# Opening of a fused attention and expert kernel: the norm, transposes and gate logits issued batch by batch, batch 0's operand split moved to VectorE, five unused matmuls ahead

### What is the reference?

```python
xn = layernorm(x)                         # (8, 512, 128)
K, Q, V = split(xn @ W_KQV.T)             # 16 heads of 8
Q, K = rope(Q), rope(K)
probs = softmax(causal(Q @ K.T / sqrt(8)))
s = (probs @ V) @ W_O.T
t = xn * rsqrt(mean(xn * xn) + eps) * norm_scale
logits = t @ gate_w + gate_b              # (4096, 8)
top_v, top_i = top_k(logits, 2)           # weights: softmax(top_v)
y = sum over the two experts of w_e * (swiglu(t @ w1_e + b1_e) @ w2_e + b2_e)
out = x + s * silu(xn + y)
```

### What was edited?

The opening becomes events of the timeline. Each batch's norm, transposes, copy, store and logits get steps of their own, so that TensorE takes logits of one batch beside the norm of another; the bank of the logits and of the ranks, and the three banks of the transposes, are others. The rope of batch 0 stands between norms, and its `sum`, `rest` and `low` run on VectorE, the last two inside the routing. A few tensor-scalar operations become tensor-tensor operations with a broadcast constant, two of GpSimd's four fills of the operand stacks wait for the last normed row, the store of the transposes follows the stack loads, the load of the expert weights moves from the end of the opening to step 5 of batch 0, and batch 0's key-by-query scores rather than its query-by-key scores wait for the routing. Five matmuls whose product nothing reads are put ahead on TensorE.

```diff
-CUT_BY_DVE = (2,)
+CUT_BY_DVE = (0, 2)
...
+    for b in range(B):
+        put(-2, 2 * b, "norm", b)
+        put(-2, 2 * b, "T", b)
+        put(-2, 2 * b + 1, "xnT", b)
+        put(-2, 2 * b + 1, "xnout", b)
+        put(-2, 2 * b + 3, "logits", b)
+        put(-2, 24, "xnTout", b)
+    for c in range(2):
+        put(-2, 5 + 2 * c, "Q", (0, c))
+        put(-2, 12 + 2 * c, "rope", (0, c))
+    put(-2, 1, "gate", 0)
+    for name, k in (("sum", 16), ("hi", 16), ("rest", 20), ("mid", 21), ("low", 21), ("parts", 22)):
+        put(-2, k, name, 0)
+    for half in range(2):
+        put(-2, 23, "stack", (0, half))
+    put(-2, 16, "ms", 0)
+    put(-2, 19, "rr", 0)
+    put(-2, 20, "rank", 0)
+    put(-2, 20, "route", 0)
+    put(-2, 22, "rowt", 0)
+    put(-2, 22, "clear", 0)
+    put(-2, 22, "e2", 0)
+    put(0, 2, "pvzero", 0)
+    put(0, 5, "wload", 0)
...
-        for c in range(2):
-            put(i, q0 + 2 * c, "Q", (b, c))
-        apart = (4, 7, 8, 11, 12) if i >= 0 else (4, 5, 7, 8, 10)
-        for name, k in zip(("sum", "hi", "rest", "mid", "low"), apart):
-            put(i, q0 + k, name, b)
-        put(i, 24 if b == 1 else q0 + 11 if b == 0 else q0 + 15, "parts", b)
-        put(i, 25 if b == 1 else q0 + 12 if b == 0 else q0 + 17, "stack", (b, 0))
-        put(i, 39 if b > 1 else 26 if b == 1 else q0 + 13, "stack", (b, 1))
+        if b > 0:
+            for c in range(2):
+                put(i, q0 + 2 * c, "Q", (b, c))
+                put(i, q0 + 2 * c, "rope", (b, c))
+            apart = (4, 7, 8, 11, 12) if i >= 0 else (4, 5, 7, 8, 10)
+            for name, k in zip(("sum", "hi", "rest", "mid", "low"), apart):
+                put(i, q0 + k, name, b)
+            put(i, 24 if b == 1 else q0 + 15, "parts", b)
+            put(i, 25 if b == 1 else q0 + 17, "stack", (b, 0))
+            put(i, 39 if b > 1 else 26, "stack", (b, 1))
...
-    put(-2, 5, "logits", 0)
-    put(-2, 6, "rank", 0)
-    put(-2, 6, "route", 0)
-    put(-2, 39, "wload", 0)
-    put(-2, 12, "rowt", 0)
-    put(-2, 12, "clear", 0)
-    put(-2, 14, "e2", 0)
...
+WARM_UP = 5
...
-        LOGIT_BANK, RANK_BANK = S_BANK
+        T_BANKS, LOGIT_BANK, RANK_BANK = (0, 2, 3), PV_BANK, 1
...
-            for b in range(B):
-                sp.wait_ge(rows_ready, NQ * (b + 1))
-                sp.dma_start(xn_rows[b], xall[:, NQ * b:NQ * (b + 1), :]).then_inc(xn_out, 16)
-            for b in range(B):
-                sp.wait_ge(xnT_copied, b + 1)
-                sp.dma_start(xnT_d[:, b * S:(b + 1) * S], xnT[:, b * S:(b + 1) * S]).then_inc(xnT_out, 16)
-
             for i, k, events in steps():
                 for name, a in events:
-                    if name == "xv":
+                    if name == "xnout":
+                        sp.wait_ge(rows_ready, NQ * (a + 1))
+                        sp.dma_start(xn_rows[a], xall[:, NQ * a:NQ * (a + 1), :]).then_inc(xn_out, 16)
+                    elif name == "xnTout":
+                        sp.wait_ge(xnT_copied, a + 1)
+                        sp.dma_start(xnT_d[:, a * S:(a + 1) * S], xnT[:, a * S:(a + 1) * S]).then_inc(xnT_out, 16)
...
-            for par in range(2):
-                nc.gpsimd.memset(ks[par][:, :, :].bitcast(F32), BF16_ONES).then_inc(stacks_made[par], 1)
-                nc.gpsimd.memset(qs[par][:, :, :].bitcast(F32), 0.0).then_inc(stacks_made[par], 1)
+            nc.gpsimd.memset(ks[0][:, :, :].bitcast(F32), BF16_ONES).then_inc(stacks_made[0], 1)
+            nc.gpsimd.memset(qs[0][:, :, :].bitcast(F32), 0.0).then_inc(stacks_made[0], 1)
...
+                        pool.wait_ge(rows_ready, NT)
+                        nc.gpsimd.memset(ks[1][:, :, :].bitcast(F32), BF16_ONES).then_inc(stacks_made[1], 1)
+                        nc.gpsimd.memset(qs[1][:, :, :].bitcast(F32), 0.0).then_inc(stacks_made[1], 1)
...
-            for b in range(B):
-                act.wait_ge(xnT_ready, b + 1)
-                nc.scalar.copy(xnT[:, b * S:(b + 1) * S], bank[:, b % 4, :]).then_inc(xnT_copied, 1)
-                if b == 3:
-                    act.wait_ge(r_dve, R_MS)
-                    nc.scalar.activation(sq[:, :], va[:, :], ACT.Sqrt).then_inc(sq_done, 1)
 
...
+                    if name == "xnT":
+                        act.wait_ge(xnT_ready, a + 1)
+                        nc.scalar.copy(xnT[:, a * S:(a + 1) * S], bank[:, T_BANKS[a % 3], :]).then_inc(xnT_copied, 1)
+                    elif name == "ms":
+                        act.wait_ge(r_dve, R_MS)
+                        nc.scalar.activation(sq[:, :], va[:, :], ACT.Sqrt).then_inc(sq_done, 1)
+                    elif name == "oc":
...
-            link(v.tensor_scalar(va[:, :], mv[:, :, 1], EPS, None, ALU.add))
+            dve.wait_ge(consts_made, CONSTS)
+            link(v.tensor_tensor(va[:, :], mv[:, :, 1], eps[:, :].to_broadcast([P, NT]), ALU.add))
...
-                link(v.tensor_scalar(rt[:, :], rt[:, :], -0.5, 1.5, ALU.mult, ALU.add))
+                link(v.scalar_tensor_tensor(rt[:, :], rt[:, :], -0.5, three_halves[:, :].to_broadcast([P, NT]), ALU.mult, ALU.add))
...
-            link(v.tensor_tensor(rt[:, :], rs[:, :], rs[:, :], ALU.mult))
-            link(v.tensor_tensor(rt[:, :], rt[:, :], mv[:, :, 1], ALU.mult))
-            link(v.tensor_scalar(va[:, :], rt[:, :], EPS, None, ALU.add))
-            assert n_r[0] == R_MS
-            for t in range(NT):
-                v.tensor_scalar(xall[:, t, :], xall[:, t, :], mv[:, t, 0:1], rs[:, t:t + 1],
-                                ALU.subtract, ALU.mult).then_inc(rows_ready, 1)
-
-            v.memset(bank[:, PV_BANK, :], 0.0).then_inc(pv_zeroed, 1)
-
-            dve.wait_ge(small_in, 16 * SMALL_LOADS)
-            link(v.tensor_scalar(gate[:, :], gate[:, :], scale[:, 0:1], None, ALU.mult))
-            assert n_r[0] == R_GATE
-            rsqrt(rr[:, :], 2)
-            assert n_r[0] == R_RR
...
-                dve.wait_ge(logits_ready, 1)
-                dve.wait_ge(consts_made, CONSTS)
+                dve.wait_ge(logits_ready, B)
                 link(v.tensor_tensor(te(lg), te(bank[:, LOGIT_BANK, 0:NE]), over_e(rr[:, :]), ALU.mult))
                 link(v.tensor_tensor(te(lg), te(lg), over_t(gate_b[:, :]), ALU.add))
                 top(v1, oh1)
+                cut(nc.vector, dve, "rest", 0)
                 link(v.scalar_tensor_tensor(te(lg), te(oh1), MASKED, te(lg), ALU.mult, ALU.add))
                 top(v2, oh2)
+                cut(nc.vector, dve, "low", 0)
...
+                    elif name == "norm":
+                        for t in range(NQ * a, NQ * (a + 1)):
+                            v.tensor_scalar(xall[:, t, :], xall[:, t, :], mv[:, t, 0:1], rs[:, t:t + 1],
+                                            ALU.subtract, ALU.mult).then_inc(rows_ready, 1)
+                    elif name == "gate":
+                        dve.wait_ge(small_in, 16 * SMALL_LOADS)
+                        link(v.tensor_tensor(gate[:, :], gate[:, :], scale[:, :].to_broadcast([P, E]), ALU.mult))
+                        assert n_r[0] == R_GATE
+                    elif name == "ms":
+
+                        link(v.tensor_tensor(rt[:, :], rs[:, :], rs[:, :], ALU.mult))
+                        link(v.tensor_tensor(rt[:, :], rt[:, :], mv[:, :, 1], ALU.mult))
+                        link(v.tensor_tensor(va[:, :], rt[:, :], eps[:, :].to_broadcast([P, NT]), ALU.add))
+                        assert n_r[0] == R_MS
+                    elif name == "rr":
+                        rsqrt(rr[:, :], 2)
+                        assert n_r[0] == R_RR
+                    elif name == "pvzero":
+                        v.memset(bank[:, PV_BANK, :], 0.0).then_inc(pv_zeroed, 1)
...
-            for b in range(B):
-                pe.wait_ge(rows_ready, NQ * (b + 1))
-                if b >= 4:
-                    pe.wait_ge(xnT_copied, b - 3)
-                for t in range(NQ):
-                    ins = nc.tensor.transpose(bank[:, b % 4, P * t:P * (t + 1)], xall[:, NQ * b + t, :], ident[:, :])
-                ins.then_inc(xnT_ready, 1)
+            pe.wait_ge(zeroed, 1)
+            pe.wait_ge(r_dve, 1)
+            for n in range(WARM_UP):
+                nc.tensor.matmul(bank[:, T_BANKS[0], :], ident[:, :], zero[:, 0:512], start=True, stop=True)
...
+                if b == 0 and k == 0:
+                    pe.wait_ge(routed, 1)
...
-                if b == 0 and k == 0:
-
-                    pe.wait_ge(routed, 1)
...
-                    if name == "logits":
-                        pe.wait_ge(xnT_copied, B)
+                    if name == "T":
+                        pe.wait_ge(rows_ready, NQ * (a + 1))
+                        atleast(pe, xnT_copied, a - 2)
+                        for t in range(NQ):
+                            ins = nc.tensor.transpose(bank[:, T_BANKS[a % 3], P * t:P * (t + 1)], xall[:, NQ * a + t, :], ident[:, :])
+                        ins.then_inc(xnT_ready, 1)
+                    elif name == "logits":
```

(34 more changed lines are left out.)

### Where does the old version spend its time?

How to read it: one execution, slowest core, us unless ns; L and a number is a source line. 1 busy time by engine, 2 the same in 40 slices (tenths; PEclk the granted TensorE clock), 3 DMA queues, 4 the chain that set the end, 5 groups by cost and what they waited for, 6 DMA issues and landing times.

```text
span 576.4 us, 11759 instructions
## 1 busy us (share of the span) xinstructions
PE 459.6 (80%) x3606; PEld 294.0 (51%) x3658; DVE 488.9 (85%) x1775; ACT 353.3 (61%) x679; POOL 393.6 (68%) x511
## 2 busy tenths in 40 slices
PE   0380575786799899989999899989999886877875
PEld 0270111433376576666676667656676654434432
DVE  6948698699679989999899989998999986898672
ACT  0236010455576777787877777688877854556871
POOL 9341777777356977598667866698578857777750
PEclk9985655799899999999999999999999999999996
DMA  8966937515431264215621354116421365465661
GB/s 253 360 209 112 210 129 162 149 46 136 122 76 49 58 142 94 65 31 121 123 66 48 85 114 104 51 28 149 111 60 30 92 104 139 121 157 135 179 175 48
DMA packets 71945, 66.89 MB, mean 116 GB/s; under 512 B 9627, under 2 KB 63643, under 8 KB 69787
## 3 DMA queue, kind: packets, MB, share of 16 engines
q1 hardware_dynamic: 67787, 57.74, 40.2%
q0 software_dynamic: 4096, 8.40, 5.5%
HBM read 37.65 MB, written 28.45 MB: 115 GB/s over the span
## 4 chain that ended last, share of the span: by engine, by line
DVE 46%; PE 21%; POOL 14%; issue 9%; DMA 6%; ACT 2%; SPq 1%; DVEq 0%; POOLq 0%
DVE bank L803 16%; POOL sorted_d L558 11%; DVE lin L871 6%; PE bank L1030 6%; DVE glu L867 4%; DMA xall<-xn_d 4%; DVE lin L881 3%; DVE rowmax L803 3%; PE bank L1102 3%; PE bank L992 2%; PE bank L1080 2%; PE bank L1004 2%; PE bank L1090 1%; DVE xall L725 1%; PE bank L963 1%
## 5 line engine op out<-in xcount | busy, mean ns | idle before, releaser
L803 DVE CUSTOM_DVE_ANT_0 bank<-bank,mask 128x512 f32<-128x512 f32 (+3 forms) x512 | 239.8, 512 | 41.2 <-PE bank L992 40.1
L608 ACT ACTIVATE probs<-bank 128x512 f32<-128x512 f32 x320 | 187.6, 603 | 87.7 <-PE bank L973 65.0
L992 PE MATMUL bank<-ks,qs 96*128 96x512 bf16 (+3 forms) x512 | 133.2, 324 | 50.5 <-DVE rowmax L803 29.7
L546 POOL TENSOR_SCALAR lin<-lin,xall 128x128 f32<-128x128 f32 x144 | 90.8, 640 | 76.0 <-DVE lin L871 76.0
L963 PE MATMUL bank<-qs,ks 128*128 128x384 bf16 (+3 forms) x460 | 103.3, 295 | 3.8 <-ACT probs L608 2.2
L992 PEld LDWEIGHTS bank<-ks,qs 96*128 96x128 bf16 x512 | 44.2, 101 | 102.5 <-DVE rowmax L803 66.7
L1030 PE MATMUL bank<-probs,vs 128*16 128x512 f32 (+3 forms) x1024 | 85.2, 453 | 2.3 <-ACT probs L608 0.7
L558 POOL DMA_INDIRECT sorted_d<-xall,index x64 | 64.0, 1001 | 32.7 <-issue 19.1
L803 DVE DVE_READ_ACCUMULATOR2_ANT rowmax<- 128x1 f32 x512 | 71.2, 139 | 0.0
L669 ACT COPY xall<-weights 128x840 f32 x72 | 64.2, 892 | 4.4 <-issue 3.8
L963 PEld LDWEIGHTS bank<-qs,ks 128*128 128x128 bf16 x512 | 47.4, 99 | 34.9 <-issue 4.1
(11 more groups left out here) (157 smaller groups left out, 708.7 us busy)
## 6 DMA issues: line engine op xcount, KB each, us to landing
parts_d<-parts SPq DMA_DIRECT2D x16, 384.0 KB, 4.5
ks<-parts_d SPq DMA_DIRECT2D x96, 64.0 KB
sorted_d<-probs SPq DMA_DIRECT2D x4, 1152.0 KB, 8.5
xs<-sorted_d SPq DMA_DIRECT2D x72, 64.0 KB, 2.5
y_d<-slot SPq DMA_DIRECT2D x72, 64.0 KB, 1.5
xall<-in_x SPq DMA_DIRECT2D x16, 256.0 KB, 4.7
xp<-xnT_d SPq DMA_DIRECT2D x14, 256.0 KB, 2.9
qs<-parts_d SPq DMA_DIRECT2D x16, 192.0 KB
```

Of the source, the lines that this page charges most:

```text
L546: nc.gpsimd.tensor_scalar(lin[:, a % HBUF, at], lin[:, a % HBUF, at], chosen[:, a % WBUF, LIN_B + c:LIN_B + c + 1], None, ALU.add).then_in ...
L608: nc.scalar.activation(dst, src, ACT.Exp, scale=float(DH) ** -0.5).then_inc(exp_done, 1)
L803: ins = v.tensor_tensor_reduce(out=scores, in0=scores, in1=mask[:, S - w:S], scale=1.0, scalar=LEAST, op0=ALU.add, op1=ALU.max, accum_out= ...
L992: ins = nc.tensor.matmul(out[:, col:col + w], qs[par][0:MROW, h, P * qt:P * (qt + 1)], ks[par][0:MROW, h, 0:w], start=True, stop=True, ski ...
```

### What were the times without the change?

| what | us |
|---|---|
| median of 3 runs (573.12 to 578.58) | 577.48 |
| profiled execution, its own time | 578.22 |
| span of its trace | 576.4 |
| DVE busy in the span | 488.9 (85%) |
| PE busy in the span | 459.6 (80%) |
| POOL busy in the span | 393.6 (68%) |
| DVE's last routing instruction (L792) begins, and takes | 58.61, 0.20 |
| first scatter (L558) begins | 59.09 |
| last scatter's DMA begins, and takes | 150.15, 2.23 |
| first expert tile's load, and its transpose on PE | 152.40, 155.56 |
| DVE busy from 140 to 160 us, and from 120 to 140 us | 12.76, 19.79 of 20 |

### What happened to the run time?

Run time went up by 0.91%.

| what | before | changed |
|---|---|---|
| median, us (21 runs each) | 576.82 | 582.49 |
| lowest to highest, us | 571.53 to 579.48 | 576.35 to 590.9 |
| ratio to before, with 95% interval | 1 | 1.0091 (1.0066 to 1.0115) |

What follows compares the result with a forecast made beforehand. One serial chain was taken to bound the opening: norm, logits, routing, 64 scatters, first expert tile. The last scatter gains 1.5 + 1.2 = 2.7 us; 577.5 - 2.7 gives 574.8 us, 8 times in 10 between 570.5 and 578.5.

Steps and rivals of the forecast that it cites:

- The routing starts and ends earlier, the first scatter some 6 us: Opening, VectorE: routing starts near 34.4 instead of 42.03 us and ends near 52.4 instead of 58.8, 6.4 earlier.
- Most of this does not reach the end of the scatters: GpSimd, after eight scatters at 62.5 us, waits for batch 1's split near 66.5; the last scatter gains only 2.7 us.
- The time falls by what the last scatter gains: First expert tile, awaited by VectorE and TensorE around 150 us: total falls by the last scatter's gain, up to about 7 us.
- The strongest way to slower: Batch 0: weights land after VectorE reaches their scaling, holding it some 10 us; about 581 us total; slower by over 1%: 0.10.
- The rival cause: Opening, TensorE, from the experiments: clock falls to 0.50 from 22 us, logits end at 37.9; weights early stays above 580 us.

### Why was the prediction wrong?

The main cause of the slowdown is one line of the change: the load of the expert weights (3 MB) moved from the end of the opening to a place right ahead of the load of batch 2's transposed `x` (256 KB) on the same queue. That load took 11.5 us behind the weights, and 2.8 us with the two in the other order. TensorE, which runs its program in order, waited 8.7 us for it. With the weights' old place put back and the rest of the change kept, the kernel took 573.8 us against 576.8 before (ratio 0.9936, 0.9902 to 0.9969); with that line alone put into the kernel before, 586.1 us (1.0173, 1.0118 to 1.0229). The opening gave some 4 us, the line took some 9 to 10, and the sum agrees with the measured 0.9% (1.0066 to 1.0115).

Point by point:

- *The routing starts and ends earlier, the first scatter some 6 us.* It held, and the gain was taken too small. VectorE's first small operation takes 0.19 us as a tensor-tensor and not 6.20 as a tensor-scalar. The logits end at 31.9 us (forecast 33.5), and the routing begins at 32.0; the 34.4 that was forecast left 0.9 us between the two, where the traces before and after have about 0.1 or less. The first scatter begins at 50.09 instead of 59.09, 9.0 us earlier. On the 6.20 us the Trainium skill's page "SBUF — State Buffer", section "SBUF: two separate sides", states that VectorE's two-port modes and GpSimd share a port pair that one of them holds for a whole instruction. The trace before agrees, since that tensor-scalar ended at 19.83 us, with GpSimd's fills (the last ended at 19.78); in the changed kernel a tensor-tensor at 27.69 took 0.18 us while a fill ran. At the place of the 6.20 us no fill runs any more in the changed kernel, so no run tells what the other form of the operation brought there and what the moved fills did.
- *Most of this does not reach the end of the scatters, because GpSimd's split of batch 1 (its three subtractions and sums) waits for a chain that begins with the loads of batch 0's stacked operands.* The mechanism held: GpSimd stood idle for 2.5 us ahead of the split (4.07 with the weights in their old place; some 4 were forecast). Its size did not: batch 0's last subtraction began at 39.07 us and ended at 40.3 (forecast 42.6, before 43.87), TensorE had its first stacked operands at 56.35 instead of 61.49, and the last scatter began at 143.5, or 145.5 with the weights in their old place, against 150.15. That is 4.7 to 6.6 us earlier; 2.7 was forecast.
- *The time falls by what the last scatter gains.* This is the step that failed. It took the scatters for the only thing that holds the first expert tile. That tile also needs ScalarE's copy of the chosen expert's weights, and the copy needs the bias, which SP's queue stores and loads behind batch 2's split and stack loads. Before, the two came close together: the last scatter's data landed at 152.38 us, the load of the scattered rows at 155.42, the bias load began at 150.79, and the copy ended at 154.98. So an earlier last scatter alone could have moved the tile by some 0.4 us (an estimate from 155.42 and 154.98), and not by 2.7. In the changed kernel the last scatter came 6.6 us earlier and the first tile 3.9 us later, at 159.50.
- *The strongest way to slower is that VectorE waits for the late weights at their scaling, which gives 581 us.* The number was near and the cause another, so the nearness is luck. The scaling did not wait: the weights landed by 117.6 us (issued at 105.86, 11.7 us to landing), and the scaling began at 135.2. The late load was weighed for its own reader only. Its price for the transfer behind it was not worked out, although the program shows that the load of `x` comes next on that queue.

That the kernel with the weights' old place took 573.8 us, near the forecast 574.8, does not bear the forecast's sum out either: there the copy of weights, not the scatters, released the first tile, and the last scatter gained 4.7 us and not 2.7.

The Trainium skill's page "DMA: Bandwidth & Descriptors", section "Queues, rings and completion order", says that on each DMA engine descriptors are consumed in ring order. The trace agrees: behind the weights the load of `x` landed at 118.15 us, 0.6 us after the second load of weights (117.6), and in the other order the same 256 KB took 2.8 us instead of 11.5.

The rival cause, that TensorE's clock fell early and the logits ended late, does not explain the median. In an execution of 582.4 us the granted clock stayed at 1.00 until 28.2 us and the logits ended 10 us earlier than before. Without the five unused products the logits ended at 40.7 us in an execution of 593.2 us; four executions of that kernel took 583.8 to 593.2 us. They do not give the products' price in the median well: the ratio to the kernel before has the interval 1.0088 to 1.0305, which overlaps the changed kernel's.

Left open: how much of the 4 us that the opening gave comes from the earlier scatters and how much from the earlier stack of batch 0. With the weights in their old place, the copy of weights released the first tile (at 151.19) and not the scatters, so the stack's chain, batch 1's first score being 4.6 us earlier than before (98.78 against 103.41), seems to set it; no run moved the one without the other. Nor did a run put the load of `x` on another queue than the weights.

### What carries over to other kernels?

When a large load moves on a queue, ask first what stands behind it there and who waits for that: a small load on the path of an in-order engine can pay for the transfer ahead of it, here a wait of 8.7 us, and trading the two places gave it back (median 575.2 us instead of 582.5). Before counting the gain of the chain that ends last, look for the second chain that ends at the same instruction; here it ended 0.4 us ahead of the first (154.98 and 155.42 us), and a change that eases the first and burdens the second loses.

### What did the runs show of the hardware that was not expected?

Five matmuls that nobody reads went with another level of TensorE's clock. With them ahead, eight logits matmuls took 0.96 us (the first eight 1.06) until the granted clock fell at 28.2 us; without them, in an execution of 593.2 us, eight took 1.71 to 1.72 all through the opening. They are not the only way to the higher level: the kernel before has none, and from 28 us on four of its transposes took 0.66 us, near the 0.60 to 0.63 that four took at 1.00 and far from the 1.06 to 1.09 at 0.50. What the products are worth in the median is not shown, as one of four executions without them took 583.8 us.

In the trace without them the column of the granted clock reads 1.00 from 10 to 42 us although the matmuls run at the pace that they have at 0.50 in another trace: where the durations and the column differ, the durations show the level.

The wait for one load cost more than its 8.7 us on TensorE. The granted clock fell to 0.50 at 110.2 us, soon after TensorE had run out of work at 109.6, and came back to 1.00 only at 123.8, with TensorE at work again since 118.3; two Q multiplications of that stretch began 5.9 us apart, and 3.2 apart without the wait, at 1.00.
